# VectorE takes one more step of C products per unit, and GpSimd 15 products less, in a two-direction Mamba scan

## The chip, the cores and the metric

One launch runs on all 8 cores of one Trainium2 chip. Cores 0 to 3 take one image of the batch and cores 4 to 7 the other; the four cores of an image compute the same scans and each writes a quarter of the output rows. There is no traffic between cores. The metric is device microseconds of the slowest core.

## The reference

```python
x1 = einsum('ij,bcj->bci', spiral_eye, x).transpose(0, 2, 1)   # a permutation of 4096 tokens of 256 features
x2 = flip(x1, axis=1)
m1, m2 = _mamba(_layernorm(x1), ...m1), _mamba(_layernorm(x2), ...m2)
# inside _mamba: 512 channels, 16 states, convolution of 4 taps, then the scan over 4096 tokens
def step(h, inp):
    xt, dtt, Bt, Ct = inp
    dA = jnp.exp(dtt[:, :, None] * A)
    h = h * dA + (dtt * xt)[:, :, None] * Bt[:, None, :]
    return (h, jnp.einsum('bds,bs->bd', h, Ct))
y = (ys + x * D) * silu(z);  return y @ out_proj
# two more permutations (despiral), concatenation, and a 1x1 convolution 512 -> 256 with a bias
```

## The kernel before

The scan is cut into 16 units: 2 directions of 8 chunks of 512 tokens. A unit has 16 steps; a step takes two of the 16 states for two of the four 128-channel groups, so it has four blocks of 128 x 512. For every step `g`:

- GpSimd forms the inputs u x B of all four blocks in one instruction of 128 x 2048 (line 1284), into a buffer of the ring `hb` (5 deep). It waits for the row pair of B (line 676, ring of two, broadcast from DRAM by SyncE) and for the sums of step g - 5.
- ScalarE writes the four decays exp(delta x A) into the four PSUM banks `da_ps` (line 1144). Ahead of blocks 0 and 2 of step g it copies the last column of the states of step g - 1 (`save_low`, `save_high`), and waits for what `scan` or `times_c` of that step has done with the bank.
- VectorE runs the recurrence per block (line 1349) and multiplies by C (line 1355). In its program order: scan 0, scan 1, C product 0, C product 1, scan 2, scan 3.
- The C products of blocks 2 and 3 are GpSimd's, in one instruction of 128 x 1024 (line 1214), three steps later, ahead of its input product of step g + 3. In the steps listed by `vector_alone(n)`, VectorE forms these two as well, right behind scan 3 and ahead of the next step's scan 0; GpSimd then has no C product for that step. In such a step VectorE's scans 2 and 3 write to PSUM (`da_ps`), otherwise to the buffer in `arena`.
- TensorE sums the products over the states by transposing matmuls (line 824), three steps later.

Around this each unit does other work at fixed steps: TensorE and ScalarE make the next unit's projections, convolution and step sizes; ScalarE runs silu with two table loads at step 5; in units 1 to 5, at step 12, four tiles of normed tokens are turned by TensorE and copied by ScalarE (line 929), and at step 13 ScalarE copies the step-size product `d2` (line 966) between the decays of blocks 0 and 1. GpSimd forms delta x x (line 1223) at steps 2 and 12 and issues indirect DMAs: many in units 1 to 6, and again in unit 15 for the final gathers (line 1232). All orders are written out by hand, and each engine runs its own in order; the SyncE queue issues the loads of B (line 676) and C (line 686), then pieces of the permutation matrices that wait for ScalarE (line 613).

The C products that move are governed by three places:

```python
def vector_blocks(g):
    n, s = divmod(g, STEPS_PER_UNIT)
    return BLOCKS if s in vector_alone(n) else BLOCKS - 2
...
        def save_high(g):
            if vector_blocks(g) < BLOCKS:
                save_buffers(g, 2)
            else:
                save_banks(g, 2, 2)
```

`save_buffers` (line 1021) waits for scan 3 of the step, `save_banks` (line 1014) for the C product of block 3.

Of the kernel before, what the change touches and what calls it, by code (L numbers as in the profile page):

```python
# [19 lines left out]
NCH = L // T  # L20
# [27 lines left out]
SILU_AFTER = 5  # L48
# [20 lines left out]
GATHER_UNITS = 6  # L69


def vector_alone(n):

    if n == 0:
        return (1, 3, FIRST_SILU_AFTER, 9, 12, 15)
    return (2, SILU_AFTER, 9, 12, 15) if n in (GATHER_UNITS, NCH - 1) else (2, SILU_AFTER, 7, 9, 12, 15)


def vector_blocks(g):
    n, s = divmod(g, STEPS_PER_UNIT)  # L80
    return BLOCKS if s in vector_alone(n) else BLOCKS - 2
# [1516 lines left out]
```

## Time and profile before

| | |
|---|---|
| median of 3 runs | 1895.12 us (1893.42 to 1897.4) |
| the profiled execution's own time | 1890.03 us |
| its span, slowest core (core 4) | 1888.2 us |
| spans of the 8 cores | 1875.5 to 1888.2 us (core 3: 1887.3, core 7: 1887.0, core 5: 1875.5) |
| busy in the span | GpSimd 92%, VectorE 90%, ScalarE 76%, TensorE 71% |

The profiled time is 1.8 us above its span and 5.1 us below the median. On core 4 the first scan starts at 107.1 us and the last one ends at 1851.8 us. Units start at 107.1, 221.0 (unit 1), 776.0 (unit 6), 994.5 (unit 8) and 1743.5 us (unit 15).

### The profile page before, as it was taken

The numbers are of one execution on the slowest core, as the hardware profiler recorded it, in microseconds if no ns is written. First come the engines' busy times: TensorE is split into PE (matmuls) and PEld (weight loads), VectorE is DVE, ScalarE is ACT, GpSimd is POOL, SyncE is SP. The second block draws the span as 40 slices with busy tenths as digits, with TensorE's granted clock in tenths as the row PEclk, the third lists the DMA queues.
The fourth block names the chain that finished last, engine by engine and source line by source line (L and its number), as shares of the span: only waits on it lengthen the run. The fifth ranks groups of instructions, "written<-read, shape, count | busy, mean of one in ns | idle before, by whom it ended". The sixth has DMA issues, their size and how long they took to land.

```text
span 1888.2 us, 24674 instructions; the slowest of 8 cores (1875.5 to 1888.2 us)
## 1 busy us (share of the span) xinstructions
PE 1340.5 (71%) x7554; PEld 933.8 (49%) x7554; DVE 1703.3 (90%) x1883; ACT 1425.8 (76%) x2998; POOL 1728.5 (92%) x577
## 2 busy tenths in 40 slices
PE   1767786868678585856868686777768776776575
PEld 1335455546455454535555554545455554545354
DVE  0079899999999999999999999999999999999994
ACT  3478787777778787787878878887887878887653
POOL 0089999999999999999999999999999999999994
PEclk9978887978788697877869887888979887887888
DMA  8968888898898888779887878988888889887552
GB/s 253 301 218 265 274 252 259 247 253 230 273 274 231 258 252 248 257 218 280 254 250 237 250 248 259 272 243 269 240 265 250 257 247 264 266 240 228 168 183 80
DMA packets 149885, 463.19 MB, mean 245 GB/s; under 512 B 19920, under 2 KB 41680, under 8 KB 149744
## 3 DMA queue, kind: packets, MB, share of 16 engines
q1 hardware_dynamic: 141072, 444.59, 79.0%
q0 software_dynamic: 5120, 10.52, 1.8%
q10 hardware_dynamic: 3552, 6.42, 1.0%
q8 instruction: 62, 1.02, 0.2%
q14 instruction: 79, 0.65, 0.1%
HBM read 434.20 MB, written 27.26 MB: 244 GB/s over the span
## 4 chain that ended last, share of the span: by engine, by line
POOL 40%; DMA 40%; issue 8%; DVE 4%; PE 4%; ACT 2%; SPq 1%; POOLq 0%; ACTq 0%; DVEq 0%
DMA arena<-bc_scr 38%; POOL arena L1284 33%; POOL arena L1214 4%; PE g_ps L800 2%; DVE da_ps L1349 1%; DVE arena L1349 1%; DMA arena<-spiral_dram 1%; POOL arena L1260 1%; DVE arena L1355 1%; SPq L601 1%; POOL arena L1223 1%; PE g_ps L790 1%; PE y_ps L824 0%; DMA arena<-x_tok_dram,rows 0%; PE y_ps L879 0%
## 5 line engine op out<-in xcount | busy, mean ns | idle before, releaser
L1284 POOL TENSOR_TENSOR arena<-arena 128x2048 f32<-128x2048 f32 x256 | 1158.7, 4533 | 20.0 <-issue 14.7
L1349 DVE TENSOR_TENSOR_SCAN da_ps<-da_ps,arena 128x512 f32<-128x512 f32 x700 | 860.4, 1273 | 57.2 <-POOL arena L1284 37.5
L1144 ACT ACTIVATE da_ps<-arena 128x512 f32<-128x512 f32 x1024 | 685.0, 684 | 17.1 <-ACT arena L956 0.4
L824 PE MATMUL y_ps<-arena 128*128 128x128 f32 x4096 | 597.2, 310 | 73.3 <-POOL arena L1214 72.2
L824 PEld LDWEIGHTS y_ps<-arena 128*128 128x128 f32 x4096 | 555.9, 163 | 174.9 <-POOL arena L1214 79.6
L1355 DVE TENSOR_TENSOR arena<-da_ps,arena 128x512 f32<-128x512 f32 x700 | 443.8, 676 | 2.0 <-DMA arena<-bc_scr 1.8
L1349 DVE TENSOR_TENSOR_SCAN arena<-da_ps,arena 128x512 f32<-128x512 f32 x324 | 396.8, 1266 | 1.0 <-ACT da_ps L1144 1.0
L1214 POOL TENSOR_TENSOR arena<-arena 128x1024 f32<-128x1024 f32 x162 | 382.0, 2358 | 1.1 <-ACT arena L1021 0.5
L1014 ACT ACTIVATE arena<-da_ps 128x2 f32<-128x2 f32 x350 | 58.8, 168 | 265.3 <-DVE arena L1355 256.8
L800 PE MATMUL g_ps<-arena 128*128 128x512 f32 x512 | 231.8, 595 | 9.0 <-ACT arena L939 7.4
L991 ACT ACTIVATE arena<-arena 128x1024 f32<-128x1024 f32 x192 | 200.6, 1045 | 0.0
L790 PE MATMUL g_ps<-arena 128*128 128x512 f32 x256 | 131.3, 660 | 26.8 <-ACT arena L939 23.3
L742 PE MATMUL g_ps<-arena 128*128 128x2 bf16 x1536 | 50.9, 166 | 138.2 <-issue 98.9
L811 PE MATMUL g_ps<-arena 16*128 16x512 f32 x128 | 97.8, 893 | 69.8 <-ACT arena L956 64.2
L800 PEld LDWEIGHTS g_ps<-arena 128*128 128x128 f32 x512 | 92.0, 189 | 105.7 <-issue 93.2
L838 PE MATMUL y_ps<-arena 128*128 128x128 f32 x512 | 83.4, 327 | 60.8 <-ACT arena L1036 60.8
L742 PEld LDWEIGHTS g_ps<-arena 128*128 128x128 bf16 x1536 | 48.9, 104 | 150.5 <-issue 126.0
L838 PEld LDWEIGHTS y_ps<-arena 128*128 128x128 f32 x512 | 77.7, 235 | 70.2 <-issue 65.4
L806 PE MATMUL g_ps<-arena 128*48 128x512 f32 x128 | 91.9, 886 | 27.4 <-issue 27.4
L1255 POOL DMA_INDIRECT arena<-x_tok_dram,rows x32 | 31.6, 987 | 77.9 <-ACT arena L920 74.3
L790 PEld LDWEIGHTS g_ps<-arena 128*128 128x128 f32 x256 | 52.9, 219 | 85.7 <-issue 56.8
L1223 POOL TENSOR_TENSOR arena<-arena 128x1024 f32<-128x1024 f32 x32 | 75.5, 2360 | 17.6 <-DVE arena L1328 17.6
(97 smaller groups left out, 1001.0 us busy)
## 6 DMA issues: line engine op xcount, KB each, us to landing
arena<-bc_scr SPq DMA_DIRECT2D x512, 512.0 KB, 6.8
arena<-spiral_dram SPq DMA_DIRECT2D x216, 512.0 KB, 9.3
arena<-despiral_dram SPq DMA_DIRECT2D x64, 512.0 KB, 8.1
y_scr<-arena SPq DMA_DIRECT2D x32, 512.0 KB, 9.3
xt_scr<-arena ACTq DMA_DIRECT2D x8, 512.0 KB, 7.4
xn_scr<-arena SPq DMA_DIRECT2D x32, 128.0 KB, 9.0
arena<-xt_scr SPq DMA_DIRECT2D x8, 512.0 KB, 8.9
arena<-in_proj_dram SPq DMA_DIRECT2D x2, 512.0 KB, 20.2
```

The source lines that it names most:

```text
L742: m = nc.tensor.matmul(bank[:, 0:2], high, lay.places_bf[:, b], start=(b == 0), stop=(b == NT - 1))
L790: m = nc.tensor.matmul(bank, lay.w_in[:, k, col:col + P], moving, start=(k == 0), stop=(k == KD - 1))
L800: m = nc.tensor.matmul(bank, lay.conv_diag[:, j, a], x_pre[:, j, a:a + T], start=(a == 0), stop=(a == TAPS - 1))
L811: m = nc.tensor.matmul(bank, lay.w_dt[W:W + DTR, j * P:(j + 1) * P], proj[W:W + DTR], start=True, stop=True)
L824: m = nc.tensor.matmul(sums_at(q, b % KH), hb[g % RING][:, b, q * P:(q + 1) * P], ident, is_transpose=True, start=False, stop=last, skip_g ...
L838: m = nc.tensor.matmul(sums_at(q, k), xs[n % 2][:, at, q * P:(q + 1) * P], lay.skip_diag[n // NCH][:, at], start=(k == 0 and q % 2 == 0), ...
L991: nc.scalar.activation(piece, piece, ACT.Exp, scale=-3e38, accum_out=lay.zeros[:, p.cell:p.cell + 1]).then_inc(counted, 1)
L1144: nc.scalar.activation(da_ps[:, b], delta(n, k), ACT.Exp, scale=a_neg[n // NCH][:, k, st:st + 1]).then_inc(da_ready, 1)
L1214: nc.gpsimd.tensor_tensor(h, h, c_bc[g % C_RING][:, T:].unsqueeze(1).to_broadcast([P, BLOCKS - first, T]), ALU.mult).then_inc(hc_pool, 1)
L1284: nc.gpsimd.tensor_tensor(hb[g % RING].rearrange("p (s k) t -> p s k t", s=2), both, rows_b, ALU.mult).then_inc(bu_ready, 1)
L1349: nc.vector.tensor_tensor_scan(h, da_ps[:, b], hb[g % RING][:, b], where[:, st, k:k + 1], ALU.mult, ALU.add).then_inc(scanned, 1)
L1355: nc.vector.tensor_tensor(hb[g % RING][:, b], da_ps[:, b], c_bc[g % C_RING][:, b // 2 * T:(b // 2 + 1) * T], ALU.mult).then_inc(hc_vector, 1)
```

## The change

```diff
     if n == 0:
         return (1, 3, FIRST_SILU_AFTER, 9, 12, 15)
-    return (2, SILU_AFTER, 9, 12, 15) if n in (GATHER_UNITS, NCH - 1) else (2, SILU_AFTER, 7, 9, 12, 15)
+    return (2, SILU_AFTER, 7, 9, 12, 15) if n in (GATHER_UNITS, NCH - 1) else (2, SILU_AFTER, 7, 9, 11, 13, 15)
```

`SILU_AFTER` is 5, `GATHER_UNITS` is 6 and `NCH - 1` is 7. In 13 units (1 to 5 and 8 to 15) step 12 leaves the list and steps 11 and 13 join it; in units 6 and 7 step 7 joins it; unit 0 is as before. VectorE's list grows from 94 of 256 steps to 109.

VectorE in unit 3, from scan 0 of step 11 (line 1349 is the scan, which is listed here as SCALAR_TENSOR_TENSOR; line 1355 the C product; x2 is two in a row). Before:

```order
L1349 SCALAR_TENSOR_TENSOR da_ps<-da_ps,arena 128x512 x2
L1355 TENSOR_TENSOR arena<-da_ps,arena 128x512 x2
L1349 SCALAR_TENSOR_TENSOR arena<-da_ps,arena 128x512 x2
L1349 SCALAR_TENSOR_TENSOR da_ps<-da_ps,arena 128x512 x2
L1355 TENSOR_TENSOR arena<-da_ps,arena 128x512 x2
L1349 SCALAR_TENSOR_TENSOR da_ps<-da_ps,arena 128x512 x2
L1355 TENSOR_TENSOR arena<-da_ps,arena 128x512 x2
L1349 SCALAR_TENSOR_TENSOR da_ps<-da_ps,arena 128x512 x2
L1355 TENSOR_TENSOR arena<-da_ps,arena 128x512 x2
L1349 SCALAR_TENSOR_TENSOR arena<-da_ps,arena 128x512 x2
```

The same place of the changed kernel, steps 11 to 13:

```order
L1349 SCALAR_TENSOR_TENSOR da_ps<-da_ps,arena 128x512 x2
L1355 TENSOR_TENSOR arena<-da_ps,arena 128x512 x2
L1349 SCALAR_TENSOR_TENSOR da_ps<-da_ps,arena 128x512 x2
L1355 TENSOR_TENSOR arena<-da_ps,arena 128x512 x2
L1349 SCALAR_TENSOR_TENSOR da_ps<-da_ps,arena 128x512 x2
L1355 TENSOR_TENSOR arena<-da_ps,arena 128x512 x2
L1349 SCALAR_TENSOR_TENSOR arena<-da_ps,arena 128x512 x2
L1349 SCALAR_TENSOR_TENSOR da_ps<-da_ps,arena 128x512 x2
L1355 TENSOR_TENSOR arena<-da_ps,arena 128x512 x2
L1349 SCALAR_TENSOR_TENSOR da_ps<-da_ps,arena 128x512 x2
L1355 TENSOR_TENSOR arena<-da_ps,arena 128x512 x2
```

The four-block steps were 12 alone and are now 11 and 13, so that step 12 is two products shorter and the steps on either side two longer.

GpSimd in unit 3, from its delta x x product of step 12 (line 1223) on. Before:

```order
L1223 TENSOR_TENSOR arena<-arena 128x1024
L1214 TENSOR_TENSOR arena<-arena 128x1024
L1284 TENSOR_TENSOR arena<-arena 128x2048
L1255 DMA arena<-x_tok_dram,rows 128x256
L1260 DMA arena<-eyes_dram,arena 128x1
L1214 TENSOR_TENSOR arena<-arena 128x1024
L1284 TENSOR_TENSOR arena<-arena 128x2048 x2
L1214 TENSOR_TENSOR arena<-arena 128x1024
```

The same place of the changed kernel:

```order
L1223 TENSOR_TENSOR arena<-arena 128x1024
L1214 TENSOR_TENSOR arena<-arena 128x1024
L1284 TENSOR_TENSOR arena<-arena 128x2048
L1255 DMA arena<-x_tok_dram,rows 128x256
L1260 DMA arena<-eyes_dram,arena 128x1
L1284 TENSOR_TENSOR arena<-arena 128x2048
L1214 TENSOR_TENSOR arena<-arena 128x1024
L1284 TENSOR_TENSOR arena<-arena 128x2048 x2
```

The C product that stood ahead of the input product of step 14 (it is that of step 11) is gone; step 12's now stands ahead of the input product of step 15, and the one of step 13, ahead of the next unit's first, is gone too.

ScalarE in step 12 of the first such unit, ahead of the decay of block 2 (line 991 counts a piece of a permutation matrix):

```order
 L1144 ACTIVATE da_ps<-arena 128x512 x2
 L991 ACTIVATE arena<-arena 128x1024
-L1021 ACTIVATE arena<-arena 128x2
+L1014 ACTIVATE arena<-da_ps 128x2
 L1144 ACTIVATE da_ps<-arena 128x512
```

The copy of step 11's last column is now the one that waits for the C product of block 3. TensorE's and SyncE's orders are the same in both kernels.

## Rows read from the trace of the kernel before

**Rows 1.** The page, busy time of each engine over the span (core 4)
```profile
PE 1340.5 (71%) x7554; PEld 933.8 (49%) x7554; DVE 1703.3 (90%) x1883; ACT 1425.8 (76%) x2998; POOL 1728.5 (92%) x577
```

**Rows 2.** Busy time by stretch: units 1-5, 6-7, 8-14, 15
```profile
core 4: us, PE busy (x) PEld busy (x) DVE busy (x) ACT busy (x) POOL busy (x), PEclk, DMA share, GB/s
221.00:776.00 555.00, 414.46 (x2430) 291.77 (x2428) 534.40 (x599) 434.37 (x947) 538.99 (x181) 0.80 0.86 254
776.00:994.50 218.50, 156.04 (x838) 109.62 (x838) 207.97 (x222) 173.91 (x352) 215.43 (x70) 0.79 0.82 246
994.50:1743.50 749.00, 552.48 (x2981) 384.46 (x2980) 732.38 (x785) 605.00 (x1208) 734.71 (x231) 0.85 0.86 253
1743.50:1851.50 108.00, 67.07 (x363) 52.55 (x361) 101.11 (x107) 65.37 (x143) 105.74 (x39) 0.82 0.49 157
```

**Rows 3.** VectorE's waits in units 1-5: us in total, times, longest
```profile
DVE da_ps L1349 <- POOL arena L1284: 12.6, 20, 1.6
DVE da_ps L1349 <- ACT da_ps L1144: 5.4, 7, 1.8
```

**Rows 4.** The same in units 6 and 7
```profile
DVE da_ps L1349 <- POOL arena L1284: 7.9, 10, 2.0
```

**Rows 5.** The same in units 8-14
```profile
DVE da_ps L1349 <- ACT da_ps L1144: 10.6, 14, 1.4
DVE da_ps L1349 <- POOL arena L1284: 6.0, 10, 0.8
```

**Rows 6.** The same in unit 15
```profile
DVE da_ps L1349 <- POOL arena L1284: 6.8, 5, 2.0
```

**Rows 7.** VectorE's waits from unit 1 on, core 3 (one row), core 7
```profile
DVE da_ps L1349 <- POOL arena L1284: 28.5, 32, 2.2
...
DVE da_ps L1349 <- POOL arena L1284: 27.1, 31, 2.0
...
DVE arena L1355 <- DMA arena<-bc_scr: 3.0, 2, 2.5
```

**Rows 8.** VectorE in order of time, unit 3, steps 11 to 14: start, us
```profile
526.42 2.44 DVE L1349 TENSOR_TENSOR_SCAN da_ps<-da_ps,arena 128x512 f32<-128x512 f32 x2
...
532.32 1.27 DVE L1355 TENSOR_TENSOR arena<-da_ps,arena 128x512 f32<-128x512 f32 x2
533.50 1.28 DVE L1349 TENSOR_TENSOR_SCAN da_ps<-da_ps,arena 128x512 f32<-128x512 f32 x1
535.47 1.29 DVE L1349 TENSOR_TENSOR_SCAN da_ps<-da_ps,arena 128x512 f32<-128x512 f32 x1 [0.69 <-ACT da_ps L1144]
...
540.64 2.47 DVE L1349 TENSOR_TENSOR_SCAN da_ps<-da_ps,arena 128x512 f32<-128x512 f32 x2 [0.34 <-POOL arena L1284]
```

**Rows 9.** ScalarE in order of time, the same steps
```profile
526.73 0.19 ACT L1021 ACTIVATE arena<-arena 128x2 f32<-128x2 f32 x1
...
534.17 0.69 ACT L966 ACTIVATE arena<-g_ps,arena 128x512 f32<-128x512 f32 x1 [1.58 <-PE g_ps L811]
534.76 0.68 ACT L1144 ACTIVATE da_ps<-arena 128x512 f32<-128x512 f32 x1
```

**Rows 10.** GpSimd in order of time, the same steps
```profile
533.74 2.36 POOL L1214 TENSOR_TENSOR arena<-arena 128x1024 f32<-128x1024 f32 x1
536.04 9.04 POOL L1284 TENSOR_TENSOR arena<-arena 128x2048 f32<-128x2048 f32 x2
```

**Rows 11.** VectorE in order of time, step 6 of unit 7
```profile
927.11 1.29 DVE L1349 TENSOR_TENSOR_SCAN da_ps<-da_ps,arena 128x512 f32<-128x512 f32 x1 [0.73 <-ACT da_ps L1144]
```

**Rows 12.** GpSimd (steps 1, 2) and VectorE (step 2), unit 15
```profile
1742.42 9.00 POOL L1284 TENSOR_TENSOR arena<-arena 128x2048 f32<-128x2048 f32 x2
...
1755.55 2.44 DVE L1349 TENSOR_TENSOR_SCAN da_ps<-da_ps,arena 128x512 f32<-128x512 f32 x2
```

**Rows 13.** VectorE's waits in unit 15 on core 7
```profile
DVE da_ps L1349 <- POOL arena L1284: 5.4, 3, 2.0
```

**Rows 14.** The page, loads of B and C: count, KB, us to landing
```profile
arena<-bc_scr SPq DMA_DIRECT2D x512, 512.0 KB, 6.8
```

## The prediction

> **What bounds the kernel now.** I read the engines' shares first. GpSimd is busy 92% of the span and VectorE 90% [rows 1], so by shares alone GpSimd is the fuller engine by 25 us of 1888. A share is a mean over stages, so the next view is the busy time by stretch. It shows two engines level with each other almost everywhere: in units 8 to 14, 749 us long, VectorE is busy 732.4 and GpSimd 734.7; in units 1 to 5 (555 us) 534.4 and 539.0; only in units 6 and 7 (208.0 against 215.4) and in unit 15 (101.1 against 105.7), where the gathers lie, is GpSimd clearly the fuller [rows 2]. The third view is who VectorE waits for, since the recurrence ends last. It waits for GpSimd's input product 12.6 us in units 1 to 5, 7.9 in 6 and 7, 6.0 in 8 to 14 and 6.8 in 15 [rows 3 to 6], 33.3 us together from unit 1 on. It waits for ScalarE's decays 5.4 us in units 1 to 5 and 10.6 in 8 to 14 [rows 3, 5]. So both engines run nearly without a pause and the end is set by VectorE's own work, plus 33 us of waits for GpSimd, plus waits for ScalarE.
>
> **What the change adds.** VectorE gets 30 C products. Of a pair, the first starts at 532.32 and the scan behind it at 533.50 [rows 8]: 1.18 us a pair, and 15 pairs make 17.7 us. All of it lies on VectorE, which has no idle time of its own to hide it; it can only take the place of waits. By stretch: 5.9 us in units 1 to 5, 2.4 in 6 and 7, 8.3 in 8 to 14 and 1.2 in 15.
>
> **What it removes.** GpSimd loses 15 products of 2.30 us from start to start (533.74 to 536.04) [rows 10], 34.5 us in all. These shorten nothing by themselves; they let GpSimd run ahead, and the most they can return is the 33.3 us of waits. Per unit the balance between the two engines moves by 2.3 + 1.2 = 3.5 us. I go through the stretches on core 4.
>
> Units 8 to 14: the waits for GpSimd are 6.0 us, 0.9 a unit, against a balance that moves by 3.5 a unit. I let all of them go. Sum: -6.0 + 8.3 = +2.3 us. This is the stretch where the change loses: half the run has less than 1 us a unit to give and is charged 1.18.
>
> Units 6 and 7: no unit loses a step here, step 7 is added. GpSimd's chain in unit 6 is 2.3 us shorter up to step 10 (the last four-block step of unit 5 that it skips) and 4.7 from there; VectorE is 1.2 longer from step 8. Since VectorE gets its own bound back in between, I count 5.8 of the 7.9 us as returned [rows 4]. ScalarE's waits of 0.7 us behind step 7 go too, because step 7 now lasts longer. Sum: -5.8 - 0.7 + 2.4 = -4.1, say -4.2 us.
>
> Unit 15: GpSimd runs without a pause from step 1 to 11, held by the final gathers, and no C product is taken from it before step 14. What it saves there is only the larger lead with which it enters. On core 4 its input product of step 2 is ready at 1751.42, and VectorE scans it at 1755.55 [rows 12]: a lead of 4.1 us, with 6.8 us of waits to come. Core 7 waits 5.4 us in that unit [rows 13], 1.4 less. The lead is limited by the five buffers and by the queue, and no row shows its ceiling; I take 2.2 us, somewhat more than core 7's 1.4, with 0 and 6.8 as the bounds. Sum: -2.2 + 1.2 = -1.0 us.
>
> Units 1 to 5: the 12.6 us for GpSimd go and 5.9 come. But two waits for ScalarE come back. The first is at step 6, where ScalarE has just run silu and its table loads: where GpSimd is not late, VectorE waits 0.73 us there for ScalarE [rows 11]; four of the five units now hide it behind a wait for GpSimd, 3.0 us. The second is at step 13. Now scan 1 of step 13 comes 0.69 us late [rows 8], because ScalarE's decay for it (534.76 to 535.44) stands behind the copy of d2, which waited 1.58 us for TensorE's product, which waited for the four turned tiles [rows 9]. That row starts from the copy of step 11's last column at 526.73, which needs scan 3 of step 11. In the changed kernel it needs the C product of block 3, which ends where step 12 starts: step 12 starts 1.18 later than before (526.42 + 1.18 = 527.60), so the copy starts at about 527.65, 0.92 later than at 526.73. ScalarE and TensorE then follow back to back, and the decay ends near 536.36. Step 12 has lost its pair, so VectorE wants it at 527.60 + 5.91 + 1.18 = 534.69, and waits 1.7 us where it waited 0.7. I add 0.9 us a unit, 4.5 us, with 0 and 1.18 a unit as bounds (nothing, if ScalarE catches up; all of the shift, if TensorE's part grows). Behind it GpSimd is ready early: the product removed ahead of step 14 makes that step's inputs 2.3 us earlier, so the 0.34 us there [rows 8] goes. Sum: -12.6 + 5.9 + 3.0 + 4.5 = +0.8 us.
>
> Unit 0 is unchanged. **The sum** on core 4 is +0.8 - 4.2 + 2.3 - 1.0 = -2.1 us. The metric is the slowest core, however, and on core 4 GpSimd costs most. On cores 3 and 7 VectorE waits for GpSimd 28.5 and 27.1 us instead of 33.3 [rows 7]. If the same 6.7 us remain there (2.1 in units 6 and 7, 4.6 in unit 15), 21.8 and 20.4 us return, against additions of 24.5 us (17.7 + 3.0 + 4.5 - 0.7): +2.7 and +4.1, so 1890.0 and 1891.1 us. On core 7 the C products also wait 3.0 us for late loads of C [rows 7]; SyncE issues these loads behind those of B, so a GpSimd that is ahead gets them issued earlier, and I take half of it back, an estimate, 1.5 us. The slowest core then lands near 1889.6 us, +1.4 against 1888.2. The profiled execution stands 1.8 above its span and would take 1891.4; the median of the runs stands 5.1 above the profiled 1890.03, and +1.4 on 1895.12 gives 1896.5.
>
> **A rule against the rows.** By shares GpSimd is the fullest engine, and relieving it would move the fullest share from 1728.5 to VectorE's 1703.3 + 17.7 = 1721.0 [rows 1], which is 7.5 us less, 1887.6 on the median; that belongs to the faster rival below and is inside its chance of 0.26. The Trainium skill says the same (Perfetto Trace Analysis, section Optimization Strategy): the engine with the highest occupancy is to be optimized first. It also names the trap, that regimes differ; on these rows the second holds, since in units 8 to 14 the two are level within 2.3 us of 749.
>
> **Rivals.** *Faster, by the fuller engine.* If the waits at step 13 don't grow and the lead covers all of unit 15, 4.5 and 4.6 us more are returned, and +1.4 becomes -7.7: 1887.4. Its places are unit 15 and step 13 of units 1 to 5. It decides if GpSimd enters unit 15 with a lead of over 8 us (4.1 now plus the rest of 6.8 less what I took), or if ScalarE has slack that its chain from 526.73 on doesn't show. For it speaks the higher share of GpSimd; against it that the ring is five deep, and that ScalarE waits for TensorE inside that chain.
>
> *Slower, by the load of B.* VectorE's 17.7 us are certain, the returns are not. GpSimd's input product needs the load of B, which is issued when the input product two steps back has ended; with four-block steps at 7, 9, 11, 13 and 15 there is one input product and one C product in between, 4.5 + 2.3 = 6.8 us [rows 10], and a load of B or C takes 6.8 us in the median [rows 14]. If that load paces GpSimd so that only half of the waits goes, core 7 gets back 10.2 of 20.4 us, and the time is 24.5 - 10.2 = +14 us: 1909. It decides where loads take well above 6.8 us for many steps in a row. Against it: GpSimd's work in a unit is then 103 us (734.7 / 7 - 2.3) in a unit of 107. A milder form leaves the load alone: step 13 is late by the full 1.18, 1.4 us more in five units, and nothing of core 7's late C loads returns; then it is 4.1 + 1.4 = +5.5 us, 1900.6.
>
> *TensorE late.* Its sums of step 12 now need GpSimd's product, which comes ahead of the input product of step 15. They are due at step 15 and read at the earliest two steps on; I cost this at nothing, and at most one C product, 2.3 us, once at each unit's end, if the reserve were gone.
>
> **Chances.** Level within 0.2% (3.8 us, about what a measurement of this kernel can tell): 0.47. The faster rival, 1885 to 1891: 0.26. The slower one in its mild form, and TensorE late, 1899 to 1903: 0.19; the strong form, 1903 to 1912: 0.08. The range 1887 to 1903 leaves out the strong form and the far end of the faster one.
>
> **What would show it.** VectorE's waits for GpSimd fall from 33.3 to about 7 us, nearly all in units 6 and 15; its waits for ScalarE rise to 10 to 13 us in units 1 to 5, with 1.7 us at step 13; units 8 to 14 last about 751 us, and units 6 and 7 about 214. I am wrong if unit 15 gets 4 us shorter, if step 13 stays at 0.7, or if waits for GpSimd stay at the steps 4 and 14.

## The result, and the profile after

| | changed | before | ratio, 95% interval |
|---|---|---|---|
| first comparison, 19 runs each | 1904.78 us (1895.74 to 1919.56) | 1894.54 us (1885.94 to 1904.68) | 1.0060 [1.0044, 1.0076] |
| three later ones of the same two kernels, on three chips | 1889.86, 1892.30, 1896.81 us | 1890.12, 1891.59, 1894.03 us | 1.0002, 1.0008, 1.0013 |

The changed kernel came out 0.6% slower, 1.8 us above the upper end of the forecast range. On three later occasions, each on a chip of its own, it was level; which chip the first comparison ran on is not on record. What differs between the occasions is TensorE's granted clock in single stretches, and what these stretches cost a kernel. A comparison of the old kernel with itself (below) gave 0.9975 [0.9957, 0.9993], so a deviation of 0.25% in one ratio need not be a property of the kernel. Executions in which a whole die was slowed (one of the changed kernel's 19 here) are left out of the ratios and of the counts of cores below.

The profiled execution took 1900.08 us. Its page, the busy time of each engine on the slowest core (core 7), against [rows 1]:

```profile
PE 1365.1 (72%) x7554; PEld 952.6 (50%) x7554; DVE 1718.4 (91%) x1913; ACT 1425.7 (75%) x2998; POOL 1695.3 (89%) x562
```

VectorE has 30 instructions more and GpSimd 15 less, as the change says. TensorE has the same count and 22 us more busy time than the same core had before (1342.7 us): its instructions have become longer. The view of spans and mean granted clocks by core shows where:

```profile
core 0: 1894.5 us, clock 0.812
core 1: 1885.4 us, clock 0.806
core 2: 1886.7 us, clock 0.807
core 3: 1896.7 us, clock 0.811
core 4: 1887.0 us, clock 0.824
core 5: 1874.6 us, clock 0.825
core 6: 1888.2 us, clock 0.809
core 7: 1898.0 us, clock 0.810
```

Cores 4 and 5 have a higher clock than the six others. Against the profile of before their spans moved by -1.2 us (1888.2 to 1887.0) and -0.9 us (1875.5 to 1874.6); those of the six others rose by 4.2 to 12.5 us. So I take the two groups apart.

**Core 4, where the sum was made.** Busy time by stretch (units 1-5, 6-7, 8-14, 15; columns as in [rows 2]):

```profile
221.80:779.00 557.20, 413.39 (x2430) 290.54 (x2428) 539.72 (x610) 434.80 (x947) 530.91 (x176) 0.80 0.83 254
779.00:991.70 212.70, 155.90 (x835) 110.19 (x836) 209.22 (x227) 173.88 (x352) 208.57 (x68) 0.79 0.82 255
991.70:1742.90 751.20, 557.28 (x3000) 389.61 (x2997) 739.85 (x799) 604.72 (x1208) 721.51 (x224) 0.84 0.84 252
1742.90:1848.90 106.00, 66.15 (x347) 51.28 (x346) 102.17 (x110) 65.22 (x143) 100.46 (x38) 0.80 0.51 156
```

VectorE's waits in the same four stretches (total, times, longest), which answer to [rows 3 to 6]:

```profile
DVE da_ps L1349 <- ACT da_ps L1144: 13.3, 11, 2.5
DVE da_ps L1349 <- POOL arena L1284: 1.5, 3, 0.8
...
DVE da_ps L1349 <- POOL arena L1284: 1.0, 1, 1.0
...
DVE da_ps L1349 <- ACT da_ps L1144: 9.9, 14, 1.3
DVE da_ps L1349 <- POOL arena L1284: 0.9, 2, 0.5
...
DVE da_ps L1349 <- POOL arena L1284: 3.8, 2, 2.0
```

The waits for GpSimd fell from 33.3 to 7.2 us; those for ScalarE in units 1 to 5 rose from 5.4 to 13.3. VectorE's timeline at step 13 of unit 3 answers to [rows 8], ScalarE's to [rows 9]:

```profile
534.35 1.29 DVE L1349 TENSOR_TENSOR_SCAN da_ps<-da_ps,arena 128x512 f32<-128x512 f32 x1
537.11 1.29 DVE L1349 TENSOR_TENSOR_SCAN da_ps<-da_ps,arena 128x512 f32<-128x512 f32 x1 [1.47 <-ACT da_ps L1144]
```

```profile
528.38 0.17 ACT L1014 ACTIVATE arena<-da_ps 128x2 f32<-128x2 f32 x1 [0.89 <-DVE arena L1355]
...
535.81 0.69 ACT L966 ACTIVATE arena<-g_ps,arena 128x512 f32<-128x512 f32 x1 [1.59 <-PE g_ps L811]
536.39 0.68 ACT L1144 ACTIVATE da_ps<-arena 128x512 f32<-128x512 f32 x1
```

The copy waits for the C product of block 3 (0.89 us), everything behind it is as far apart as before, and the wait of scan 1 at step 13 is 1.47 where it was 0.69.

**The cores with the lower clock.** In units 2 to 6 the clock of cores 0 to 3, 6 and 7 stands at 0.81 for 229 to 245 us in each core's sum. That is a value between the two levels of 1.2 and 2.4 GHz, and it does not occur in the profile of before, on any core. The same part of unit 2 on core 3 and on core 4, 47 us (columns as in [rows 2]):

```profile
338.00:385.00 47.00, 44.55 (x242) 28.21 (x240) 44.10 (x49) 36.11 (x72) 44.87 (x16) 0.81 0.74 231
```

```profile
338.00:385.00 47.00, 38.81 (x240) 24.34 (x240) 46.20 (x53) 37.84 (x79) 46.02 (x16) 0.95 0.74 235
```

At 0.81 TensorE needs 44.55 us for about as many instructions as it does in 38.81 us on core 4, where the clock is 0.95 in the mean: it has hardly a pause left. VectorE's busy time falls with it, 46.20 to 44.10. The link between the two is in ScalarE's timeline of step 5, core 3 first, then core 4 (line 800 forms the products of the convolution, lines 943 and 944 take the last of them, line 1041 is silu):

```profile
369.75 0.69 ACT L1144 ACTIVATE da_ps<-arena 128x512 f32<-128x512 f32 x1
372.48 0.22 ACT L943 ACTIVATE arena<-arena 128x12 f32<-128x12 f32 x1 [2.04 <-PE g_ps L800]
372.60 0.67 ACT L944 ACTIVATE arena<-g_ps,arena 128x512 f32<-128x512 f32 x1
373.17 0.69 ACT L1144 ACTIVATE da_ps<-arena 128x512 f32<-128x512 f32 x1
373.88 1.28 ACT L1041 ACT_TABLE_LOAD   x1
```

```profile
368.59 0.69 ACT L1144 ACTIVATE da_ps<-arena 128x512 f32<-128x512 f32 x1
369.22 0.20 ACT L943 ACTIVATE arena<-arena 128x12 f32<-128x12 f32 x1
369.32 0.67 ACT L944 ACTIVATE arena<-g_ps,arena 128x512 f32<-128x512 f32 x1
369.89 0.68 ACT L1144 ACTIVATE da_ps<-arena 128x512 f32<-128x512 f32 x1
370.59 1.28 ACT L1041 ACT_TABLE_LOAD   x1
```

On core 3 ScalarE stands 2.04 us in front of the last convolution product, silu and the decays behind it come later by that, and VectorE's first scan of step 6 pays, again core 3, then core 4:

```profile
379.43 2.47 DVE L1349 TENSOR_TENSOR_SCAN da_ps<-da_ps,arena 128x512 f32<-128x512 f32 x2 [2.86 <-ACT da_ps L1144]
```

```profile
376.13 2.47 DVE L1349 TENSOR_TENSOR_SCAN da_ps<-da_ps,arena 128x512 f32<-128x512 f32 x2 [0.73 <-ACT da_ps L1144]
```

In the units concerned this wait is 2.5 to 3.1 us instead of 0.7. In the profile of before it is 0.6 to 0.8 us on seven of the eight cores in these units, though most of the rows there name GpSimd: the two engines were level, and ScalarE alone gives the same 0.73. The Trainium skill (TensorE: Matmul & The Clock Gate, Part 1) describes a limiter that takes a whole die to 13/16 of the clock once three of its cores run dense matmuls. The value agrees with the 0.81 of the rows; that a whole die falls does not, since here cores 6 and 7 were at 0.81 while 4 and 5, on the same die, were not.

### The profile page after: what moved, and what is told of

The parts are those of the page before. It is cut to its first block, busy times and chain, and to the rows that moved or that the text cites. A ratio compares the mean times of both kernels' runs of the same rounds, so it can differ in the third digit from the quotient of the medians.

```text
span 1898.0 us, 24704 instructions; the slowest of 8 cores (1874.6 to 1898.0 us)
## 1 busy us (share of the span) xinstructions
PE 1365.1 (72%) x7554; PEld 952.6 (50%) x7554; DVE 1718.4 (91%) x1913; ACT 1425.7 (75%) x2998; POOL 1695.3 (89%) x562
## 4 chain that ended last, share of the span: by engine, by line
DVE 31%; issue 22%; POOL 15%; PE 11%; DMA 11%; ACT 9%; SPq 1%; DVEq 0%; POOLq 0%; ACTq 0%
DVE da_ps L1349 12%; POOL arena L1284 11%; DMA arena<-bc_scr 9%; DVE arena L1349 9%; DVE arena L1355 8%; PE g_ps L800 4%; ACT da_ps L1144 2%; PE y_ps L824 2%; POOL arena L1214 2%; PE g_ps L790 2%; DVE arena L1328 2%; DMA arena<-spiral_dram 1%; ACT arena L991 1%; PE g_ps L811 1%; ACT L1179 1%
## 5 line engine op out<-in xcount | busy, mean ns | idle before, releaser
L1349 DVE TENSOR_TENSOR_SCAN da_ps<-da_ps,arena 128x512 f32<-128x512 f32 x730 | 896.8, 1271 | 46.8 <-ACT da_ps L1144 35.5
L824 PEld LDWEIGHTS y_ps<-arena 128*128 128x128 f32 x4096 | 567.8, 165 | 128.6 <-issue 71.5
L824 PE MATMUL y_ps<-arena 128*128 128x128 f32 x4096 | 605.4, 314 | 26.0 <-POOL arena L1214 22.8
L1355 DVE TENSOR_TENSOR arena<-da_ps,arena 128x512 f32<-128x512 f32 x730 | 462.7, 675 | 6.8 <-DMA arena<-bc_scr 6.7
L1349 DVE TENSOR_TENSOR_SCAN arena<-da_ps,arena 128x512 f32<-128x512 f32 x294 | 359.9, 1266 | 0.2 <-ACT da_ps L1144 0.2
L1214 POOL TENSOR_TENSOR arena<-arena 128x1024 f32<-128x1024 f32 x147 | 347.1, 2361 | 10.7 <-ACT arena L1021 10.1
L800 PE MATMUL g_ps<-arena 128*128 128x512 f32 x512 | 243.9, 622 | 5.9 <-ACT arena L939 5.9
L790 PE MATMUL g_ps<-arena 128*128 128x512 f32 x256 | 136.1, 680 | 26.7 <-ACT arena L939 22.7
L800 PEld LDWEIGHTS g_ps<-arena 128*128 128x128 f32 x512 | 96.1, 198 | 107.7 <-issue 99.2
L838 PE MATMUL y_ps<-arena 128*128 128x128 f32 x512 | 85.3, 333 | 63.6 <-ACT arena L1036 63.6
L838 PEld LDWEIGHTS y_ps<-arena 128*128 128x128 f32 x512 | 79.7, 241 | 73.2 <-issue 69.2
L806 PE MATMUL g_ps<-arena 128*48 128x512 f32 x128 | 83.8, 816 | 33.1 <-issue 33.1
L790 PEld LDWEIGHTS g_ps<-arena 128*128 128x128 f32 x256 | 54.1, 223 | 88.5 <-issue 60.0
L811 PEld LDWEIGHTS g_ps<-arena 16*128 16x128 f32 x128 | 30.1, 265 | 122.9 <-ACT arena L956 76.7
```

Source lines behind the costliest of these rows:

```text
L790: m = nc.tensor.matmul(bank, lay.w_in[:, k, col:col + P], moving, start=(k == 0), stop=(k == KD - 1))
L800: m = nc.tensor.matmul(bank, lay.conv_diag[:, j, a], x_pre[:, j, a:a + T], start=(a == 0), stop=(a == TAPS - 1))
L811: m = nc.tensor.matmul(bank, lay.w_dt[W:W + DTR, j * P:(j + 1) * P], proj[W:W + DTR], start=True, stop=True)
L824: m = nc.tensor.matmul(sums_at(q, b % KH), hb[g % RING][:, b, q * P:(q + 1) * P], ident, is_transpose=True, start=False, stop=last, skip_g ...
L838: m = nc.tensor.matmul(sums_at(q, k), xs[n % 2][:, at, q * P:(q + 1) * P], lay.skip_diag[n // NCH][:, at], start=(k == 0 and q % 2 == 0), ...
L1214: nc.gpsimd.tensor_tensor(h, h, c_bc[g % C_RING][:, T:].unsqueeze(1).to_broadcast([P, BLOCKS - first, T]), ALU.mult).then_inc(hc_pool, 1)
```

## The experiments

Each ratio is to the kernel before, in runs on the same chip. Spans of units are means over the eight cores of a profile where no core is named. "Low" counts the cores of single runs whose mean granted clock was below 0.812, which is how a run with long stretches at 0.81 shows.

**e0_again.** The changed kernel, unedited.

> The changed kernel again, unaltered, as the base of the others. Theory (the middle clock): in some stretches of units 1 to 6 the granted clock of TensorE stands at 0.81, between its levels of 0.5 and 1, on all cores of a pair or a die at once; TensorE then delivers the convolution late and VectorE waits 2.5 to 2.9 us instead of 0.7 at step 6. Expected: ratio to the kernel before 1.003 to 1.008, long stretches at 0.81 on at least half of the cores, none in units 8 to 15. Rival (the 17.7 us of added C products alone make it slower): the same ratio, but also on cores without any stretch at 0.81.

Measured: 1889.86 us, 1.0002 [0.9984, 1.0020]; low 0 of 96, against 101 of 144 in the first comparison. Neither the forecast ratio nor the stretches came: the profile has none at 0.81, and 0.73 us at step 6. Units 1 to 5 take 556.3 us (561.6 in the first profile, 554.4 before), units 8 to 14 750.2 (750.4, 746.8). So the 0.6% is not in the instruction orders alone.

**e1_late_units.** The seventh step only in units 8 to 15; units 6 and 7 keep their step 7, and units 1 to 5 are those of the old kernel. Against the changed kernel:

```diff
-    return (2, SILU_AFTER, 7, 9, 12, 15) if n in (GATHER_UNITS, NCH - 1) else (2, SILU_AFTER, 7, 9, 11, 13, 15)
+    return (2, SILU_AFTER, 7, 9, 12, 15) if n < NCH else (2, SILU_AFTER, 7, 9, 11, 13, 15)
```

> Only units 8 to 15 take 7, 9, 11, 13, 15 and units 6 and 7 take step 7; units 1 to 5 as before. Theory: the stretches at 0.81 come with units 1 to 5, so they are no more frequent than in the kernel before; units 8 to 14 last 750 us instead of 747, units 6 and 7 about 214 instead of 219, unit 15 106 instead of 107: -3 us in all, ratio 0.997 to 1.001. Rival (added VectorE work alone): 8 of the 13 longer units are here, ratio 1.003 to 1.005.

Measured: 1888.66 us, 1.0000 [0.9987, 1.0014]; low 0 of 96. Units 1 to 5 take 551.9 us, units 6 and 7 216.7, units 8 to 14 750.1 and unit 15 106.3. The late units cost what they cost in the whole change (+3.3 us), and the step 7 of units 6 and 7 returns 2.2 of it, less than the 5 expected.

**e2_early_units.** The seventh step only in units 1 to 5, the rest as before. Against the old kernel:

```diff
+    if n < GATHER_UNITS:
+        return (2, SILU_AFTER, 7, 9, 11, 13, 15)
     return (2, SILU_AFTER, 9, 12, 15) if n in (GATHER_UNITS, NCH - 1) else (2, SILU_AFTER, 7, 9, 12, 15)
```

> Only units 1 to 5 take 7, 9, 11, 13, 15; all others as before. Theory: the waits at step 6 of 2.5 to 2.9 us and the stretches at 0.81 are here as in the whole change; units 1 to 5 last 560 to 562 us in the mean over cores instead of 554; ratio 1.005 to 1.009. Rival (added VectorE work alone): 5.9 us of 17.7, ratio 1.001 to 1.003.

Measured: 1891.59 us, 1.0027 [1.0004, 1.0051]; low 18 of 88. The ratio missed the expected 1.005 to 1.009 and lies where the rival had put it. The seven runs without a low core have a median of 1890.2 us, those of the old kernel on this chip 1889.6, so what there is of a slower ratio goes with the clock, on the same chip that left e0_again and e1_late_units alone. The profile has 0.81 on cores 4 to 7 for 628 to 695 us. On cores 6 and 7 that takes in a part of each of units 1 to 5: these last 568.8 and 569.1 us, on the other six cores 555.4 to 557.2. VectorE's waits in units 1 to 5, core 6, then core 0 (the line numbers are two higher):

```profile
DVE da_ps L1351 <- ACT da_ps L1146: 27.2, 15, 3.1
```

```profile
DVE da_ps L1351 <- ACT da_ps L1146: 12.6, 11, 1.9
DVE da_ps L1351 <- POOL arena L1286: 1.9, 4, 0.7
```

**e3_step_10_12.** The seventh step at 10, with 12 kept, instead of 11 and 13. Against the changed kernel:

```diff
-    ... else (2, SILU_AFTER, 7, 9, 11, 13, 15)
+    ... else (2, SILU_AFTER, 7, 9, 10, 12, 15)
```

> Seven steps as in the change, but 10 joins and 12 stays (7, 9, 10, 12, 15) in the 13 units. It tells the position from the count. Theory: VectorE's load is the same as in the change, its wait at step 13 of units 1 to 5 goes back from 1.5 to 0.7 us (-4 us). If the middle clock comes from the count (all cores then run the same fixed pace, and their dense stretches of matmuls coincide), it is here as well and the ratio is 1.002 to 1.006; if it comes from where TensorE's gaps lie at steps 11 to 14, it is gone, and the ratio is 0.997 to 1.001.

Measured: 1889.38 us, 1.0009 [0.9985, 1.0033]; low 6 of 80. VectorE's timeline of unit 3 at scan 1 of step 13:

```profile
528.93 1.29 DVE L1349 TENSOR_TENSOR_SCAN da_ps<-da_ps,arena 128x512 f32<-128x512 f32 x1 [0.64 <-ACT da_ps L1144]
```

The wait stays at 0.64 instead of 1.47, and units 1 to 5 take 553.6 us instead of 556.3: 2.7 us, somewhat less than the 5 x 0.86 that the wait had grown. That shows the step-13 term; in the time of the slowest core it is below what the runs can tell. Low clocks came here too, so they do not need steps 11 and 13 in the list.

**e4_control, e5_more_conv_after, e6_more_conv_before.** To slow TensorE ahead of step 6 without waiting for the clock, e5 (on the changed kernel) and e6 (on the old one) form the first tap of each convolution product twice, 4 matmuls a unit more with the same result; e4 is the changed kernel as it is.

```diff
+                nc.tensor.matmul(bank, lay.conv_diag[:, j, 0], x_pre[:, j, 0:T], start=True, stop=True)
                 for a in range(TAPS):
                     m = nc.tensor.matmul(bank, lay.conv_diag[:, j, a], x_pre[:, j, a:a + T],
```

> The changed kernel once more, unaltered, to see whether the middle clock of 0.81 depends on chip and time. Theory: runs whose eight cores all have a mean granted clock of 0.82 or more take what the kernel before takes in such runs (within 2 us); only runs with a die below 0.81 are 6 to 20 us longer, in both kernels. Rival: the changed kernel is slower by 5 us or more also in runs with all cores at 0.82.

> The changed kernel with one more matmul per convolution product, its result overwritten by the product that follows (the output is unchanged). It makes TensorE late by up to 3.4 us at step 5 without a lower clock. Theory: VectorE's wait at step 6 grows from 0.7 to 1.2 to 2.0 us in units 2 to 6 and from 1.3 to 1.6 to 2.5 in the later ones, the whole is 6 to 14 us slower than the kernel before (ratio 1.003 to 1.007). Rival (TensorE has reserve at step 5 and the low clock acts elsewhere): the wait at step 6 stays, ratio within 0.002 of the changed kernel's.

> The same added matmul in the kernel before. Theory: in units 1 to 5 its convolution ends 0.7 to 1 us earlier relative to VectorE than in the changed kernel and part of the waits is hidden behind those for GpSimd, so the same lateness costs less: 2 to 9 us against the kernel before, at least 2 us less than in the changed kernel. Rival (both kernels are equally exposed): the same cost in both.

Measured, one chip: e4 1892.30 us, 1.0008 [0.9993, 1.0024]; e5 1899.85 us, 1.0046 [1.0031, 1.0062]; e6 1893.58 us, 1.0006 [0.9993, 1.0020]. The same matmuls cost the changed kernel 7.6 us (1899.85 - 1892.30) and the old one 2.0 (1893.58 - 1891.59), while the start, ahead of the first scan, grows by 2.6 and 2.8 us in the profiles. So behind the start the old kernel hides nearly all of them and the changed one pays for them: units 1 to 5 go from 556.0 us (e4) to 559.5 and units 8 to 14 from 750.2 to 753.3; in the old kernel they go from 554.4 (the profile of before) to 552.7 and from 746.8 to 747.9. As expected, e4's runs with all cores at 0.82 or more take what the old kernel's take (medians of 1891.7 and 1891.6 us), e5 is 6 to 14 us slower than the old kernel, with waits at step 6 of 1.41 us in most of units 2 to 5 and 1.71 in units 8 to 13, and e6 pays at least 2 us less. Waits of VectorE in units 1 to 5 on core 4, e5 first, then e6 (the line numbers are one higher):

```profile
DVE da_ps L1350 <- ACT da_ps L1145: 18.0, 13, 2.3
```

```profile
DVE da_ps L1350 <- POOL arena L1285: 8.4, 15, 0.9
DVE da_ps L1350 <- ACT da_ps L1145: 7.4, 10, 1.6
```

In the old kernel a later ScalarE takes the place of waits for GpSimd (8.4 us here, 12.6 in [rows 3]); in the changed one hardly anything is left to take the place of.

**e7_gather_units.** The old kernel with four more four-block steps, only in the units where GpSimd is the fuller engine [rows 2]: 3 and 7 in unit 6, 7 in unit 7, 3 in unit 15, where 7 also moves to 6. `LAST` is unit 15.

```diff
-    return (2, SILU_AFTER, 9, 12, 15) if n in (GATHER_UNITS, NCH - 1) else (2, SILU_AFTER, 7, 9, 12, 15)
+    if n == GATHER_UNITS:
+        return (2, 3, SILU_AFTER, 7, 9, 12, 15)
+    return (2, 3, SILU_AFTER, 6, 9, 12, 15) if n == LAST else (2, SILU_AFTER, 7, 9, 12, 15)
```

> A version that adds four-block steps only where GpSimd is the later engine: unit 6 takes 3 and 7, unit 7 takes 7, unit 15 takes 3 and 6 and drops 7; all others as before. Theory: each added pair costs VectorE 1.18 us and returns 2.3 us of waits for GpSimd while those last: unit 6 from 112 to 107 or 108, unit 7 to 106, unit 15 from 107.4 to 104 or 105; together -6 to -9 us, ratio 0.995 to 0.998. Rival (the returned waits turn into waits for ScalarE, at steps 3, 4 and 6 or 7): ratio 0.999 to 1.001.

Measured: 1881.98 us, 0.9961 [0.9943, 0.9979], faster than both. Unit 15 takes 103.8 us (107.4 before, 106.2 changed) and has one wait for GpSimd left, core 4 (the line numbers are two higher):

```profile
DVE da_ps L1351 <- POOL arena L1286: 1.8, 1, 1.8
```

Units 8 to 14 take 742.8 us instead of 746.8: with GpSimd ahead from unit 6 on, their waits for it are 0 to 2.0 us instead of 2.2 to 6.0, and no product was added to them.

**e8_before_again, e9_changed_again, e10_two_taps, e11_gather_again.** One chip; e8 is the old kernel against itself, e9 the changed one, e11 repeats e7, and e10 is the changed kernel with two taps of the convolution left out:

```diff
-                for a in range(TAPS):
+                for a in range(2):
...
-                                         start=(a == 0), stop=(a == TAPS - 1))
+                                         start=(a == 0), stop=(a == 1))
```

> The kernel before, unchanged, so that its cores' granted clocks are listed run by run beside those of the changed kernel on one chip. If the changed kernel itself brings the 0.81 clock about, this one has at most half as many cores below a mean clock of 0.812 as the changed kernel in the same call. If the 0.81 clock is the chip's, the two shares are alike and only its price differs: cores below 0.812 are then about 10 us longer than the others in the changed kernel (1896.3 against 1886.0 in its first 19 runs), and less than that here. Ratio 1.000.

> The changed kernel, unchanged, a third time. Theory (the change is level by itself, and the 0.6% of the first comparison is the price of stretches at clock 0.81): ratio 0.999 to 1.002 if few cores show a mean clock below 0.812, 1.004 to 1.007 if most do. Rival (the change loses by itself, by load times that differ from chip to chip): 1.004 or more with few such cores too.

> The changed kernel with only the first two of the convolution's four taps (the output is then another function); it leaves out 8 of TensorE's 16 convolution matmuls of a unit, the opposite of the added matmuls. Theory (TensorE late with the convolution before step 6 is what 0.81 costs): nothing is left to lose at clock 0.81, the wait at step 6 is at most 0.7 us in units 1 to 7 and 1.3 in units 8 to 14 whatever the clock, and cores with a low mean clock are less than 4 us longer than the others; against the changed kernel in the same call at most 0.3% faster where no core is slowed, 0.5% or more faster where most are. Rival (the low clock costs through the step-13 chain or the sums instead): the wait at step 6 stays at 2.5 to 2.9 us in units whose clock is 0.81.

> The kernel that adds three-in-a-row relief only in units 6 and 15 (steps 3 and 7 in unit 6; step 3, and 6 in place of 7, in unit 15), on another occasion. It gave 0.9961 [0.9943, 0.9979]. Expected 0.994 to 0.998 again: unit 15 about 3.5 us and units 6 and 7 about 2 us shorter, units 8 to 14 some 4 us shorter.

Measured:

| | median us | ratio | low |
|---|---|---|---|
| e8_before_again | 1891.61 | 0.9975 [0.9957, 0.9993] | 7 of 96 |
| e9_changed_again | 1896.81 | 1.0013 [0.9991, 1.0035] | 13 of 96 |
| e10_two_taps | 1892.83 | 0.9987 [0.9969, 1.0006] | 96 of 96 |
| e11_gather_again | 1886.51 | 0.9943 [0.9914, 0.9973] | 18 of 64 |

The ratio of e9 is as expected for few low cores; its rival, 1.004 or more by load times alone, did not come.

First, the share. Over the three later chips the old kernel was low in 68 of 848 core records (8%), the changed one in 20 of 288 (7%). No sign that the change brings the stretches about. (That e10 is low in all records says little: core 0 of its profile was at 0.81 for 99 us, which takes at most 0.01 off its mean, yet the mean is 0.798. With half of the convolution gone TensorE stood at its lower level of 1.2 GHz for 710 to 757 us in the eight cores of that profile, in e9's for 638 to 663.)

Second, the price. How much longer a core's span is than the mean of the cores at 0.82 and above of the same kernel and occasion:

| mean clock of the core | before | changed |
|---|---|---|
| 0.74 to 0.77 | 14.2 us (11 records) | 25.8 us (13) |
| 0.77 to 0.79 | 7.5 us (18) | 17.6 us (31) |
| 0.79 to 0.80 | 4.8 us (8) | 11.8 us (24) |
| 0.80 to 0.812 | 4.5 us (23) | 8.7 us (52) |
| 0.812 to 0.82 | 3.3 us (63) | 5.8 us (46) |

The standard errors are 0.7 to 1.7 us, apart from 2.5 for the 4.8, and the mean that the first occasion's records are set against (1881.6 us, 11 records) has one of 1.8. Below 0.74 the old kernel has eight records, 19.5 us longer, and the changed one a single record, 27.8. At an equal clock the changed kernel pays about twice as much. Of its records in the first four rows 100 of 120 are of the first occasion and none of the old kernel's are, but the last chip, which ran both, shows the same: from 0.77 to 0.812 the changed kernel's cores are 12.4 us longer (13 records, standard error 1.4), the old one's 7.0 (29 records, 1.0). My expectation for e8 was that this difference would show between low and other cores as such; it shows only at equal clock, since the few low cores of each kernel were low by different amounts.

Third, the place. e9 has a stretch at 0.81 in units 12 and 13 of core 6, e10 one in units 13 and 14 of core 4. The window up to step 6 and the scan there, e9:

```profile
1420.00:1467.00 47.00, 43.42 (x208) 27.44 (x208) 43.71 (x47) 37.82 (x71) 45.24 (x15) 0.81 0.75 224
```

```profile
1460.26 1.29 DVE L1349 TENSOR_TENSOR_SCAN da_ps<-da_ps,arena 128x512 f32<-128x512 f32 x1 [3.03 <-ACT da_ps L1144]
```

and e10:

```profile
1421.00:1467.00 46.00, 30.79 (x174) 18.88 (x175) 44.49 (x49) 37.79 (x74) 45.52 (x15) 0.82 0.78 240
```

```profile
1452.96 1.29 DVE L1349 TENSOR_TENSOR_SCAN da_ps<-da_ps,arena 128x512 f32<-128x512 f32 x1 [1.25 <-ACT da_ps L1144]
```

With half of the convolution gone TensorE is busy 30.79 us of 46, and at the same clock the wait is 1.25 us, what it is at full clock in these units. Its profile has 19 units, 15 of them among units 1 to 7, that were at 0.81 for 22 to 41 of the 45 us up to step 6: the wait is 0.73 or 0.74 us in those 15, and 1.15 or 1.25 in the four others. So the lateness comes from the convolution and not from the sums or from step 13. The whole is 0.2% faster than e9, within the 0.3% expected where few cores of the changed kernel are slowed.

Fourth, what covers it. e11's profile fell into long stretches at 0.81 on cores 0 to 3. Its units 1 to 5 are those of the old kernel; core 2 (clock 0.743 in the mean), then core 4 (0.827):

```profile
DVE da_ps L1351 <- ACT da_ps L1146: 19.8, 13, 3.0
DVE da_ps L1351 <- POOL arena L1286: 1.0, 2, 0.8
```

```profile
DVE da_ps L1351 <- POOL arena L1286: 13.6, 20, 2.0
DVE da_ps L1351 <- ACT da_ps L1146: 5.4, 8, 1.0
```

So the old kernel's step 6 is late at 0.81 as well, core 2 in unit 2:

```profile
375.62 2.47 DVE L1351 TENSOR_TENSOR_SCAN da_ps<-da_ps,arena 128x512 f32<-128x512 f32 x2 [2.60 <-ACT da_ps L1146]
```

The waits for ScalarE are 14.4 us longer on core 2 and those for GpSimd 12.6 shorter. Of both, 3.7 us is the wait at step 6, which core 4's rows put down to GpSimd. The rest is real: 10.7 us of lateness, and 8.9 us less to wait for GpSimd at steps 3, 4, 7 and 14, because GpSimd works on while VectorE stands at step 6. The stretch lasts 557.3 us on core 2 and 554.4 on core 4, 2.9 us more. In the changed kernel GpSimd's waits are nearly gone at any clock, and the same lateness is added to the time: 13 us in e2's units 1 to 5, above, and 564.1 us on core 3 of the first profile, at 0.81 in three of these units, against 557.2 on core 4. Where the old kernel has little to wait for GpSimd, in units 8 to 14, it pays too: 753.9 and 754.1 us on cores 4 and 5 of e2, at 0.81, against 745.8 to 750.3 on cores 0 to 3.

e7's gain came again, in full: e11's 0.9943 lies in the expected range.

## Why the prediction was wrong

The forecast was 1896.5 us, level, in a range of 1887 to 1903. It was 1904.78. By its steps:

- **What bounds the kernel.** Right at the full clock. GpSimd's waits were replaceable; they fell to 7.2 us on core 4, about 7 forecast.
- **Units 8 to 14, +2.3 us.** The sum was right: 749.1 to 751.3 on core 4, +2.2. In the mean of the cores it is +3.6, since the others had less than core 4's 6.0 us to give.
- **Units 6 and 7, -4.2.** The sign right, the size short: 218.5 to 212.7, -5.8. Waits for GpSimd returned 6.9 us instead of 5.8, and VectorE's own time grew by 1.3 instead of 2.4; the 0.7 us for ScalarE stayed.
- **Unit 15, -1.0.** 108.0 to 105.9, -2.1: 3.0 us of waits were returned where I took 2.2, within the bounds of 0 and 6.8.
- **Units 1 to 5, +0.8.** On core 4 +2.1 (555.1 to 557.2). The step-13 term was right: +0.86 a unit for +0.9; the 1.7 us forecast came as 0.08 at scan 0 and 1.47 at scan 1, 1.55 together. The 1.3 us too much are 1.5 us of waits for GpSimd that stayed and 0.4 us more of waits for ScalarE than forecast (2.49 us at step 1 of unit 1, 1.80 before, is among them), less 0.6 us of VectorE's own time.
- **The sum** on core 4 was -2.1. The four stretches give -3.6, and the core as a whole -1.2, because its first scan starts 1.8 us later, which the change does not touch: that the whole is near the forecast is in part luck. On the three later chips cores at 0.82 and above are 3.0, 2.6 and 1.5 us longer in the changed kernel (1882.0 against 1879.0, 1883.3 against 1880.7, 1882.8 against 1881.3); +1.4 for the slowest core was near that.
- **The step that failed: "The first is at step 6 ... VectorE waits 0.73 us there for ScalarE", and "TensorE late. ... I cost this at nothing".** I took 0.73 us from a row of a profile without 0.81 [rows 11] as the wait at step 6, and looked for a late TensorE only at the sums. What the runs showed is ScalarE waiting for the convolution product, which makes step 6 wait 2.5 to 3.1 us at clock 0.81, in both kernels; the waits for GpSimd that the change removed at steps 3, 4, 7 and 14 were what made up for it. Six of eight cores had such stretches, and e5 (7.6 against 2.0 us for the same matmuls), e10 (no growth at 0.81) and e2 and e11 (13 us with the change, 2.9 without, for units 1 to 5 at 0.81) show reserve, place and cover.
- **The rivals.** The time lies in the 1903 to 1912 given to the strong slower form, but that is luck: neither mechanism named came. The load of B did not pace GpSimd: on core 4 its input products wait 4.0 us for it (2.6 before) and 12.1 us for the sums of five steps back (1.5 before), so it is the ring of five that holds GpSimd once it is ahead. The faster rival needed a step 13 that doesn't grow and all of unit 15; it got neither, and the 1887.6 us of the rule by shares was off by 17 us in the first comparison and did not come later, with ratios of 1.000 to 1.001 instead of 0.996. The mild form reached 1900.6 by the step-13 chain and the C loads; step 13 grew by 0.86, not by 1.18. (What the Trainium skill says of the engine with the highest occupancy stands under Identifying the Most-Contended Engine, and that regimes differ under Optimization Strategy.)

What stays open: why low clocks were that common in the first comparison (101 of 144 records). The clock of the old kernel's runs there is not recorded, apart from its one profile without a stretch at 0.81. Its median of 1894.54 stands 3 to 5 us above the old kernel's runs without a low core elsewhere (1889.6 to 1891.6), the changed kernel's 12 to 15 us above its own (1889.9 to 1893.2). If the old kernel's share was the same, 3 to 5 us at about twice the price make 6 to 10 of these 12 to 15 us, an estimate; whether the change also has a larger share there, I can't say. The changed kernel at the full clock was no slower there than elsewhere: its 11 core records at 0.82 and above have a mean span of 1881.6 us, against 1882.0 to 1883.3.

## What to carry to other kernels

Waits for one engine are a reserve for the lateness of another: while VectorE stood for a late ScalarE, GpSimd caught up, and its own waits shrank by nearly as much. Before removing such waits, ask what the other chain costs in its worst stretch, above all where it leads through TensorE in an all-core kernel, and price it at a lower granted clock too. Relief belongs to the units where an engine is really the late one: four extra steps in units 6, 7 and 15, where GpSimd is the fuller engine (e7, e11), gave 0.4 to 0.6%, while seven extra steps in units 8 to 14, with 0.9 us a unit to give, cost 2.2 us on core 4 and 3.6 in the mean of the cores.

## What the runs showed of the hardware

The granted clock stood at 0.81 in stretches of up to 55 us each, up to 1077 us in sum on one core (e11), on neighbouring cores nearly together (0 and 1, 2 and 3, 4 and 5, 6 and 7) while others of the die had none; in the one of 47 us shown above TensorE was 95% busy (44.55 us). Such stretches, or mean clocks below 0.812, came on every occasion, in 0 to 70% of a kernel's core records. Halving the convolution did not do away with them: in e10's profile all eight cores have such stretches, 99 to 353 us in sum, and in that of the changed kernel beside it (e9) two have. And one kernel against itself gave an interval that leaves out 1 (0.9975 [0.9957, 0.9993]).
